# Reordering the loads of a two-stage transformer block on eight cores

## What was changed

SyncE sends the first tile of x, then only six constants, which the engines wait for at the start; the second tile of x follows. The later groups of x (tiles 2 and 3, 4 to 7, 8 to 15) each wait until wkT, wvT and woT have landed. The other constants follow at the end under a semaphore of their own, for which the engines wait ahead of the inner layers; one unused constant is gone, and ScalarE waits for no constants at the start. Values are projected one tile ahead instead of two, with a third buffer for the normed tile. GpSimd issues the first inner layer's weights within its outer program, at the beginning of iteration 14 (of -3 to 17).

```diff
-    NCONST = 9 + 2 * 4
+    NCONST, NCONST2 = 6, 2 + 2 * 4
...
-    MAIN = [("q", 0, 2), ("q", 1, 2), ("k", 0, 2), ("k", 1, 2), ("o", 0, -1), ("o", 1, -1), ("v", 0, 2), ("v", 1, 2)]
+    MAIN = [("q", 0, 2), ("q", 1, 2), ("k", 0, 2), ("k", 1, 2), ("o", 0, -1), ("o", 1, -1), ("v", 0, 1), ("v", 1, 1)]
...
     def sync_program(sp):
-        def consts():
-            for t, n in ((m_low, "m_low"), (m_upi, "m_upi"), (m_ups, "m_ups"), 
-                         (id16, "id16"), (qn2, "qn2"), (kn2, "kn2"),
-                         (sel, "sel"), (o_ms, "mask_s"), (o_mt, "mask_t")):
-                sp.dma_start(t[:], dram[n]).then_inc(D_const, 16)
-            for l in range(2):
-                for n, t in ((f"lng{l}", lng[l]), (f"lnb{l}", lnb[l]), (f"b1a{l}", b1a[l]),
-                             (f"b1g{l}", b1g[l])):
-                    sp.dma_start(t[:], dram[n]).then_inc(D_const, 16)
-
-        for g, (a, z) in enumerate(XG):
-            if g == 1:
-                consts()
+        def load_x(g):
+            a, z = XG[g]
             sp.dma_start(bass.AP(x_sb, a * D, [[NT * D, 128], [D, z - a], [1, D]]),
                          dram["x"][a * 128:z * 128, :].rearrange("(n p) d -> p n d", p=128)).then_inc(D_x[g], 16)
+
+
+        load_x(0)
+        for t, n in ((id16, "id16"), (sel, "sel"), (qn2, "qn2"), (kn2, "kn2"), (o_ms, "mask_s"), (o_mt, "mask_t")):
+            sp.dma_start(t[:], dram[n]).then_inc(D_const, 16)
+        load_x(1)
+        sp.wait_ge(D_wO[1], 16)
+        load_x(2)
+        sp.wait_ge(D_wO[2], 16)
+        load_x(3)
+        sp.wait_ge(D_wO[3], 16)
+        load_x(4)
+        for t, n in ((m_low, "m_low"), (m_upi, "m_upi")):
+            sp.dma_start(t[:], dram[n]).then_inc(D_const2, 16)
+        for l in range(2):
+            for n, t in ((f"lng{l}", lng[l]), (f"lnb{l}", lnb[l]), (f"b1a{l}", b1a[l]), (f"b1g{l}", b1g[l])):
+                sp.dma_start(t[:], dram[n]).then_inc(D_const2, 16)
...
+                    if (it, p) == (NT - 2, 0):
+
+                        pool.wait_ge(oP_pj, pj_no["k", 1, NT - 1] + 1)
+                        load_inner(0)
...
-        pool.wait_ge(oP_pj, pj_no["k", 1, NT - 1] + 1)
-        load_inner(0)
         pool.wait_ge(A_nx, NT)
...
-            src = o_oT if k == "o" else o_lnT[t % 2]
+            src = o_oT if k == "o" else o_lnT[t % 3]
...
         outer()
+        pe.wait_ge(D_const2, 16 * NCONST2)
...
-        act.wait_ge(D_const, 16 * NCONST)
         outer()
+        act.wait_ge(D_const2, 16 * NCONST2)
```

More of the change, by code:

```diff
@@ L89, in build @@
     din("m_upi", (128, 128), BF16)
-    din("m_ups", (128, 128), BF16)
     din("id16", (128, 128), BF16)
@@ L112, in build @@
     m_upi = sba("m_upi_sb", (128, 128), BF16)
-    m_ups = sba("m_ups_sb", (128, 128), BF16)
     id16 = sba("id16_sb", (128, 128), BF16)
@@ L143, in build @@
     o_lnx = ar("o_lnx", (128, D), BF16, 100800)
-    o_lnT = [ar(f"o_lnT{i}", (128, D), BF16, 102848 + i * 2048) for i in range(2)]
+    o_lnT = [ar(f"o_lnT{i}", (128, D), BF16, (102848, 104896, 136128)[i]) for i in range(3)]
     o_f = [ar(f"o_f{k}", (128, D), F32, 106944 + i * 4096) for i, k in enumerate("qk")]
@@ L151, in build @@
     o_ao = ar("o_ao", (128, D), F32, 132032)
-    o_junk = [ar(f"o_junk{i}", (128, 384), BF16, 136128 + i * 768) for i in range(2)]
     IB = []
@@ L235, in build @@
     D_x = [sem(f"D_x{g}") for g in range(5)]
-    D_const, D_wO = sem("D_const"), [sem("D_" + w) for w in ("wq", "wk", "wv", "wo")]
+    D_const, D_const2, D_wO = sem("D_const"), sem("D_const2"), [sem("D_" + w) for w in ("wq", "wk", "wv", "wo")]
     D_x1 = [sem("D_x1_0"), sem("D_x1_1")]
@@ L439, in split, with load_inner @@
             pool.tensor_scalar(part(2), r2, -1.0, 1.0, ALU.mult, ALU.mult)._wait_ge(G_self, own.n).then_inc(oG_m, 1)
+        def load_inner(l):
+            load(IB[l].wqkv, f"wqkv{l}", D, 3 * INNER, D_wA)
+            load(IB[l].wo, f"wo{l}", INNER, D, D_wA)
         def outer():
@@ L537, in load_second @@
             load_w1(l, 0, 0)
-        def load_inner(l):
-            load(IB[l].wqkv, f"wqkv{l}", D, 3 * INNER, D_wA)
-            load(IB[l].wo, f"wo{l}", INNER, D, D_wA)
-        pool.wait_ge(oP_pj, pj_no["k", 1, NT - 1] + 1)
-        load_inner(0)
         pool.wait_ge(A_nx, NT)
@@ L938, in turned_out @@
         def turned_out(k, t):
-            dst = {"lnT": o_lnT[t % 2], "oT": o_oT, "m0": mT[0], "m1": mT[1]}[k]
+            dst = {"lnT": o_lnT[t % 3], "oT": o_oT, "m0": mT[0], "m1": mT[1]}[k]
             n = 128 if k in ("m0", "m1") else D
@@ L1315, in vector_program @@
         outer()
+        dve.wait_ge(D_const2, 16 * NCONST2)
         for l in range(2):
@@ L1379, in _prep_host @@
         "rotpk": _host_tables(),
-        "m_low": low_i, "m_upi": up_i, "m_ups": up_s,
+        "m_low": low_i, "m_upi": up_i,
         "id16": np.eye(128, dtype=ml_dtypes.bfloat16),
```

## The computation

```python
x = x + layernorm(attn(layernorm(x)))     # outer stage: 16 heads, window of 256, RMS-normed q and k
x = x + layernorm(ffn(layernorm(x)))      # two inner layers
# inner layer, twice:
h = shift_token(x)                        # the second half of the features comes from the token before
q, k, v = split(h @ wqkv)                 # 8 heads of 64
q, k = rotary_xpos(l2norm(q) * qs, l2norm(k) * ks)
x = x + local_attention(q, k, v) @ wo     # window of 512
h = layernorm(shift_token(x)) @ w1 + b1   # 2 x 2730 wide
x = x + (a * gelu(g)) @ w2 + b2
```

## Where the time went without the edit

| | before |
|---|---|
| time, median of 3 runs | 2519.39 us (2517.87 to 2618.88) |
| profiled execution, its time | 2517.55 us |
| its span, slowest core (of 2506.2 to 2516.0) | 2516.0 us |
| TensorE busy | 2029.2 us (81%) |
| VectorE busy | 987.5 us (39%) |
| GpSimd busy | 888.8 us (35%) |
| ScalarE busy | 848.4 us (34%) |
| granted TensorE clock, mean of the cores | 0.919 to 0.924 |
| chain that ended last: TensorE, GpSimd, VectorE, transfers | 60%, 18%, 8%, 4% |

### One profiled run, no edit

One profiled execution on the slowest core, in us unless ns is written; L12 is line 12 of the kernel. 1 busy time (PEld: TensorE's weight loads), 2 busy tenths in 40 slices (PEclk: granted clock), 3 DMA queues, 4 the chain that ended last, 5 costly groups with the idle time before them and its releaser, 6 DMA issues.

```text
span 2516.0 us, 38021 instructions; the slowest of 8 cores (2506.2 to 2516.0 us)
## 1 busy us (share of the span) xinstructions
PE 2029.2 (81%) x14294; PEld 987.3 (39%) x14544; DVE 987.5 (39%) x1794; ACT 848.4 (34%) x1345; POOL 888.8 (35%) x1221
## 2 busy tenths in 40 slices
PE   2799999982688885599999996788873999999930
PEld 0345555540234443344444442344441444444410
DVE  0355555551355564322322212555554223322146
ACT  1355555651345553211121103455542111211011
POOL 2556666642777772100000007777741000000000
PEclk9899999995799998699999997999995999999975
DMA  9300000007500000254124327000002452054033
GB/s 193 87 9 18 18 18 18 18 27 121 83 8 8 8 4 14 55 78 76 39 38 73 58 49 119 7 8 8 6 1 51 68 87 51 11 83 62 1 116 151
DMA packets 76958, 122.29 MB, mean 49 GB/s; under 512 B 5532, under 2 KB 55324, under 8 KB 76272
## 3 DMA queue, kind: packets, MB, share of 16 engines
q0 software_dynamic: 64432, 89.60, 20.9%
q1 hardware_dynamic: 12352, 30.25, 3.7%
HBM read 167.50 MB, written 16.78 MB: 73 GB/s over the span
## 4 chain that ended last, share of the span: by engine, by line
PE 60%; POOL 18%; DVE 8%; issue 5%; DMA 4%; ACT 4%; SPq 1%; DVEq 0%; POOLq 0%; ACTq 0%; another core or an unknown queue 0%
PE pJ L681 6%; PE pX L898 5%; PE pJ L898 5%; PE pJ L823 4%; PE pJ L883 3%; PE pX L883 3%; PE tbf L883 3%; PE pS L883 3%; PE pJ L882 3%; PE pS L882 3%; PE tr L882 3%; PE pX L882 3%; POOL cols L493 2%; POOL i_t L484 2%; POOL i_t L489 2%
## 5 line engine op out<-in xcount | busy, mean ns | idle before, releaser
L1186 DVE TENSOR_REDUCE cols<-pS 128x2 f32<-128x768 f32 (+2 forms) x232 | 185.8, 801 | 254.7 <-PE pS L752 240.8
L405 POOL DMA_DIRECT2D w1bf<-w1p x44 | 39.1, 888 | 588.7 <-PE tbf L883 514.8
L1004 ACT ACTIVATE i_pt<-pX 128x768 bf16<-128x768 f32 (+2 forms) x232 | 159.0, 685 | 234.2 <-PE pX L778 223.2
L1133 DVE TENSOR_REDUCE cols<-pS 128x2 f32<-128x768 f32 (+2 forms) x128 | 115.1, 899 | 133.4 <-PE pS L614 119.9
L1287 DVE SCALAR_TENSOR_TENSOR geglu<-pX,b1a_sb,gelu 128x512 bf16<-128x512 f32 x88 | 62.0, 747 | 260.7 <-PE pX L883 260.7
L898 PE MATMUL pJ<-w2bf,geglu 128*128 128x512 bf16 (+1 forms) x686 | 158.0, 380 | 3.8 <-DVE x_sb L1295 2.2
L898 PE MATMUL pX<-w2bf,geglu 128*128 128x512 bf16 (+1 forms) x688 | 158.5, 380 | 1.0
L883 PE MATMUL pJ<-ln2T,w1bf 128*128 128x512 bf16 x352 | 138.0, 392 | 5.0 <-ACT ln2T L1047 4.2
L1060 ACT ACTIVATE gelu<-pS,b1g_sb 128x512 f32<-128x512 f32 (+1 forms) x88 | 55.6, 683 | 243.0 <-PE pS L883 243.0
L882 PE MATMUL pJ<-ln2T,w1bf 128*128 128x512 bf16 x336 | 131.7, 392 | 4.3 <-DVE ln2T L1275 4.3
L883 PE MATMUL pX<-ln2T,w1bf 128*128 128x512 bf16 x352 | 133.4, 379 | 0.7
(11 more groups left out here) (207 smaller groups left out, 4174.4 us busy)
## 6 DMA issues: line engine op xcount, KB each, us to landing
w1bf<-w1p POOLq DMA_DIRECT2D x40, 1024.0 KB, 8.5
w2bf<-w POOLq DMA_DIRECT2D x2, 5376.0 KB, 50.9
x_scratch<-x_sb SPq DMA_DIRECT2D x16, 512.0 KB, 2.6
x1b<-x_scratch SPq DMA_DIRECT2D x4, 2048.0 KB, 9.3
out<-x_sb POOLq DMA_DIRECT2D x4, 2048.0 KB, 10.1
h2B<-x_sb POOLq DMA_DIRECT2D x32, 254.0 KB, 2.7
i_wqkv<-wqkv POOLq DMA_DIRECT2D x2, 3072.0 KB, 25.8
x_sb<-x SPq DMA_DIRECT2D x1, 4096.0 KB, 61.2
```

The source lines that it names most:

```text
L1004: act.activation(bass.AP(IB[e // NT].pt[n % 3], 0, [[768, 128], [384, 2], [1, w]]), bass.AP(pX, 0, [[1024, 128], [512, 2], [1, w]]), AF.Ex ...
L1133: dve.tensor_reduce(o_mx[t % 2][:, 2 * pr:2 * pr + 2], bass.AP(pS, 0, [[1024, 128], [512, 2], [1, n]]), AX.X, ALU.max)._wait_ge(oP_s, 8 * ...
L1186: dve.tensor_reduce(i_mxp[e % 2][u % 2][:, u // 2 * 2:u // 2 * 2 + 2], bass.AP(pS, 0, [[1024, 128], [512, 2], [1, w]]), AX.X, ALU.max)._wa ...
```

## On the chip

Run time went down by 1.5%.

The changed kernel took 0.9849 of the time of the kernel before (95% interval 0.9820 to 0.9877), which is 38 us less at 2519.39 us (31 to 45): 2478.37 to 2482.85 us against 2517.87 to 2519.39 us. The prediction was 2484 us, 35 us less, with a range of 2470 to 2500 us. All these times leave out executions of either kernel in which one die showed a lower clock (0.784 to 0.887 in the changed kernel, two of its four): with them the medians are 2526.84 us against 2569.14 us, and the first of these lies above the range, since the forecast has no term for such executions.

The account below looks back on a forecast made before the run. The prediction took two seams, the start and the end of the outer stage, as bound by the one transfer that ends last. It summed 19 + 21 - 5 = 35 us gained, so 2484 us, range 2470 to 2500 us.

Parts of the forecast that it names:

- 19 us at the start: Start of the kernel: with fewer constants waited for and wqT landing about as late, the chain begins some 19 us earlier.
- 21 at the end of the outer stage: End of the outer stage: inner weights leave two iterations early, hiding their transfer; gain counted as 21 us, not 30.
- 5 given back: Outer stage: last tile's value halves, 2 x 1.73 us, plus 2 us for the early load meeting x stores; about 5 us.
- mask_t, the last constant still waited for: Start: mask_t, issued at 5.80 and landed at 23.2 before, would land at an estimated 21 with three small loads fewer ahead.
- The rotary wait becomes the limit about 603: End of the outer stage: GpSimd's hidden 12.0 us wait for the rotary table becomes the limit about 603 instead of some 624.
- Tile 0's keys should come in time: Start: tile 0's keys and held-back x come in time, since fewer transfers share the first 60 us; no loss counted.
- the 3.5 us that I had put for it: Last iterations of the outer stage: the last tile's two value halves move into an iteration lacking them, costing 2 x 1.73 us.
- 2 us more for the early load meeting the stores of x: End of the outer stage: the early load of inner weights meets the stores of x, costing 2 us.
- late tiles of x as the way to no gain: Start: held-back x arriving late eats the 19 us; with the rotary table behind w2 eating the 21, 2524 us; slower 0.03.

## Review

### Why the sum came near, and which steps of it were wrong

**The main cause.** Two transfers on which everything waited were taken out of the way, one at each end of the outer stage. At its end, the weights of the first inner layer: with their load alone put back behind the outer stage, TensorE waited 31.4 us for them again and the mean span of the cores rose by 27.7 us of the 38.0 that the change gained. At its start, constants that the first stage never reads: with all of them put back in front, the first q projection came at 43.8 instead of 25.2 us and 12.4 us of mean span were lost between the profiled executions (15.3 us between the means of four and three executions). The two make 40 to 43 us, where the change measured 38.0.

**The sum.** I forecast 19 us at the start, 21 at the end of the outer stage and 5 given back, 35 us in all. Measured were 21.7, 28.3, 9.6 given back within the outer stage, and some 2 us lost later: 38.0. The times of 2478.37 to 2482.85 us lie within 6 us of the forecast 2484, and that is in part luck: the end of the stage brought 7.3 us more than forecast and the start 2.7 more, while 4.6 us more were given back and 2 lost later. The place of both gains was right. Two steps were wrong: that the rotary table would set the end of the outer stage, and that tile 0's keys would not wait. The start's 19 us was a little small because mask_t, the last constant still waited for, landed at 18.0 us and not at 21.

**"The rotary wait becomes the limit about 603" was wrong.** I took GpSimd's wait of 12.0 us for the rotary table as the table's own cost, and so counted 21 us at the end of the outer stage, not 30. It gave 28.3. That wait belonged to the order of issue: in the kernel before, the scales that go with the table were issued at 588.16 us, behind the inner weights issued from 586.24 us on, and took 12.3 us to land. With the change the scales go out at 575.72 us, half a microsecond ahead of w2, with the inner weights landed since about 544 us, and take 3.3 us; GpSimd waits 0 to 4.2 us for the table. Only on one core does this wait hold up the first rotary multiply, by 1.3 us. With the inner weights alone put back behind the stage, the scales took 9.3 to 13.7 us again though they still went out ahead of w2, so it was the inner weights that delayed them. When the tables were made to go out behind w2, GpSimd waited 12.93 us again, the scales took 9.5 us and the kernel 2488.45 us, some 8 us more than the changed kernel. I had seen that the table would meet w2; I had not looked at what is issued ahead of the table.

**"Tile 0's keys should come in time" was wrong.** TensorE reached them at about 30.7 us and waited 6.9 us for wkT (6.0 to 7.7 us on the eight cores), a wait for which I had put nothing. It is about two thirds of the 9.6 us given back: the first q projection comes 21.7 us earlier than before, the first k projection only 15.1. My reason was that fewer transfers share the first 60 us; but wkT landed 33.6 us after its issue, against 34.7 before, so it came hardly earlier while TensorE came 21.7 us earlier. The rest is the last tile's values in an iteration that had none: from the start of tile 15's k norm to the last addition to x it was 61.2 us before and 64.9 after as means of the cores, 3.7 us more, near the 3.5 us that I had put for it. I had put 2 us more for the early load meeting the stores of x; no such cost shows (with that load put back behind the stage, the last addition moved by 0.5 us, less than the scatter of about 1 us).

**The later values neither gain nor lose.** Put back two tiles ahead, they left the mean span within 0.4 us: TensorE then waits 10.5 us for wvT at the start, tile 15's k norm starts 3.9 us later, and the last iterations win 3.1 us.

**Holding x back is what makes the short list pay.** I treated the holding back of x as a risk, and named late tiles of x as the way to no gain. It is the opposite: with x let go at once wkT took 52.0 us to land instead of 33.6, and the outer stage ended at 585.5 us, 18.3 us later than with the change and 6.2 us later than in the kernel before. So the short list without the holding back lets the outer stage end later, though the first q projection still came 17.1 us sooner than before (29.8 us). In the kernel before, the long list had kept SyncE busy until 20.75 us and so had held x back unnoticed; with the long list put back, it made no difference whether x was held (the stage ended at 580.1 and 580.0 us). The Trainium skill, page "DMA: Bandwidth & Descriptors", section "Issuing engines are not separate DMA queues", states that transfers from different engines interleave on the same 16 DMA engines; the 18.4 us by which wkT landed later with x in flight agree.

**What stays open.** Of the 40.4 us at the first inner key projection, 38.0 are left at the end. The single cores differ by more than that (their spans moved by -30.1 us on core 1 and -48.4 on core 6), and no run tells whether those 2 us are lost to anything in particular. Nor does one tell why the two gains undone alone add up to 2 to 5 us more than the change.

### What to carry to other kernels

A wait for one semaphore that counts many loads lasts until the last load on the list lands (here at 40.49 us instead of about 18): split it by first use, and issue the weights of the next stage as soon as the buffers they need are dead. A shorter list lets the loads behind it start sooner, and these may delay the one that is needed next, so decide what follows it, too: here the outer stage ended 6.2 us later than before with the short list and x let loose, and 12.1 us sooner with x held until the weights were in. Before a small load's wait is carried over into a forecast, look at what was issued ahead of it: 128 KB of scales took 3.1 to 6.9 us on the eight cores in front of a large load, and 7.9 to 13.1 us in the kernel before, behind one.

### What the runs showed of the hardware

A small transfer's issue can block for long behind large ones on the same queue: SyncE needed 0.42 us to issue m_low in the kernel before, and 24.59 us behind four groups of x (7.5 MB) when these were let loose, with GpSimd's weights in flight too. Behind the last 4 MB of x in the changed kernel, with the weights landed, the same issue took 0.57 us. SyncE's next issue came only after the 24.59 us, at 36.45 us.

The price of loads in flight was far larger than I had expected. Before x was let loose I had put 5 to 8 us for its meeting wkT and 12 us for wvT; wkT took 18.4 us longer (52.0 against 33.6) and wvT 24.0 us longer (73.1 against 49.1).
